# A mixture-of-experts loop: rows in blocks of 64 per expert, two blocks to a tile

### What does this kernel compute?

```python
xf = x.reshape(-1, d)                                # 2048 x 256
sel = jax.nn.sigmoid(xf @ expert_sel.T)              # 64 experts
sel_val, sel_idx = jax.lax.top_k(sel, N_HEADS)       # 4 of them for each row
gates = jnp.zeros((N, n_experts), dtype=x.dtype)
gates = gates.at[jnp.arange(N)[:, None], sel_idx].set(sel_val)
h = jnp.einsum('nd,kde->nke', xf, keys)              # keys 64 x 256 x 128
scores = jax.nn.relu(h) * gates[:, :, None]
out = jnp.einsum('nke,kev->nv', scores, values)      # values 64 x 128 x 256
```

### What was edited?

A block is 64 rows of one expert, and a tile holds two blocks, each with an expert of its own: 8192 / 64 + 64 = 192 blocks, 96 tiles. The first block's expert is addressed by TensorE where keys and values lie; the second block's keys and values are copied by ScalarE to `ksel` and `vsel`. The key product now has the rows as the stationary operand, 64 columns for each expert, and writes hidden rows untransposed to the upper and the lower 64 partitions; so TensorE has a further step that transposes them, and VectorE a further copy out of PSUM.

```diff
-MOE_TILES = BATCH * SEQ * TOPK // P + EXPERTS
+BLOCK = P // 2
+MOE_BLOCKS = BATCH * SEQ * TOPK // BLOCK + EXPERTS
+MOE_TILES = MOE_BLOCKS * BLOCK // P
...
+            def expert_of(n):
+
+                return pe.value_load(etile[0:1, bass.ds(2 * n, 1)], min_val=0, max_val=EXPERTS - 1)
+
             def tile_keys(n, s):
...
+                e = expert_of(n)
                 pe.wait_ge(s_xg, n + 1)
                 for k in range(KT):
-                    last = pe.matmul(sc[:, s % 2, 0:P], ksel[:, s % 4, HID * k:HID * (k + 1)], xgT[:, s % 2, P * k:P * (k + 1)],
-                                     start=k == 0, stop=k == KT - 1)
+                    pe.matmul(sc[0:BLOCK, s % 2, 0:HID], xgT[:, s % 2, P * k:P * k + BLOCK],
+                              keys[:, bass.ds(e, 1), HID * k:HID * (k + 1)].rearrange("p o d -> p (o d)"), start=k == 0, stop=k == KT - 1)
+                    last = pe.matmul(sc[BLOCK:P, s % 2, 0:HID], xgT[:, s % 2, P * k + BLOCK:P * (k + 1)],
+                                     ksel[:, s % 4, HID * k:HID * (k + 1)], start=k == 0, stop=k == KT - 1)
                 last.then_inc(s_f1, 1)
 
+            def hidden_T(n, s):
+
+                pe.wait_ge(s_h, n + 1)
+                pe.transpose(ps[2 + s % 2][:, 0:P], hid[:, s % 2, :], ident[:]).then_inc(s_th, 1)
+
             def tile_values(n, s):
 
-                if isinstance(n, int) and n == 0:
+                if n == 0:
                     pe.wait_ge(s_vals, 16)
-                e = pe.value_load(etile[0:1, bass.ds(n, 1)], min_val=0, max_val=EXPERTS - 1)
-                pe.wait_ge(s_h, n + 1)
-                pe.matmul(sc[:, 2 + s % 2, 0:DIM], hT[:, s % 2, :], vals[:, bass.ds(e, 1), :].rearrange("p o d -> p (o d)"),
-                          start=True, stop=True).then_inc(s_f2, 1)
-
-            for n in range(MOE_TILES + 2):
+                e = expert_of(n)
+                pe.wait_ge(s_vs, n + 1)
+                pe.wait_ge(s_ht, n + 1)
+                pe.matmul(sc[0:BLOCK, 2 + s % 2, 0:DIM], hT[:, s % 2, 0:BLOCK], vals[:, bass.ds(e, 1), :].rearrange("p o d -> p (o d)"),
+                          start=True, stop=True)
+                pe.matmul(sc[BLOCK:P, 2 + s % 2, 0:DIM], hT[:, s % 2, BLOCK:P], vsel[:, s % 4, :], start=True, stop=True).then_inc(s_f2, 1)
+
+            for n in range(MOE_TILES + 3):
                 if n < MOE_TILES:
                     tile_T(n, n, n // RING)
                 if 1 <= n <= MOE_TILES:
                     tile_keys(n - 1, n - 1)
-                if n >= 2:
-                    tile_values(n - 2, n - 2)
+                if 2 <= n <= MOE_TILES + 1:
+                    hidden_T(n - 2, n - 2)
+                if n >= 3:
+                    tile_values(n - 3, n - 3)
...
+            act.wait_ge(s_vals, 16)
+            def second_of(n):
+
+                return act.value_load(etile[0:1, bass.ds(2 * n + 1, 1)], min_val=0, max_val=EXPERTS - 1)
+
             def keys_of(n, s):
 
-                e = act.value_load(etile[0:1, bass.ds(n, 1)], min_val=0, max_val=EXPERTS - 1)
-                act.activation(ksel[:, s % 4, :], keys[:, bass.ds(e, 1), :].rearrange("p o d -> p (o d)"), ACT.Copy)
+                act.activation(ksel[:, s % 4, :], keys[:, bass.ds(second_of(n), 1), :].rearrange("p o d -> p (o d)"), ACT.Copy)
+
+            def vals_of(n, s):
+
+                act.activation(vsel[:, s % 4, :], vals[:, bass.ds(second_of(n), 1), :].rearrange("p o d -> p (o d)"), ACT.Copy).then_inc(s_vs, 1)
...
                     keys_of(it * 8 + (i + 1), i + 1)
+                    vals_of(it * 8 + i, i)
...
-                dve.tensor_scalar(hT[:, s % 2, :], sc[:, s % 2, 0:P], 0.0, None, ALU.max).then_inc(s_h, 1)
+                dve.tensor_scalar(hid[:, s % 2, :], sc[:, s % 2, 0:HID], 0.0, None, ALU.max).then_inc(s_h, 1)
...
+            def hidden_turned(n, s):
+
+                dve.wait_ge(s_th, n + 1)
+                dve.tensor_copy(hT[:, s % 2, :], ps[2 + s % 2][:, 0:P]).then_inc(s_ht, 1)
```

More of the change, by code:

```diff
@@ L243, in build_program @@
         ends = sb_in(m4, "ends", [EXPERTS, CHUNKS_X, 2])
-        iota_t = sb_in(m4, "iota_t", [EXPERTS, MOE_TILES])
+        iota_t = sb_in(m4, "iota_t", [EXPERTS, MOE_BLOCKS])
         iota_ee = sb_in(m4, "iota_ee", [EXPERTS, P])
         iota_j = sb_in(m4, "iota_j", [P, GROUP, TOPK])
-        owner = sb_in(m4, "owner", [EXPERTS, MOE_TILES])
+        owner = sb_in(m4, "owner", [EXPERTS, MOE_BLOCKS])
         gate = sb_in(m4, "gate", [P, ENTRIES])
@@ L255, in build_program @@
         xgT = sb_in(m3, "xgT", [P, 2, KT * P])
+        hid = sb_in(m3, "hid", [P, 2, HID])
         ksel = sb_in(m3, "ksel", [P, 4, KT * HID])
+        vsel = sb_in(m3, "vsel", [P, 4, DIM])
         hT = sb_in(m3, "hT", [P, 2, P])
         ysb = sb_in(m3, "ysb", [P, RING, DIM])
-        etile = sb_in(m3, "etile", [P, MOE_TILES], I32)
+        etile = sb_in(m3, "etile", [P, MOE_BLOCKS], I32)
         etile_f = sb_in(m3, "etile_f", [P, MOE_TILES])
@@ L297, in build_program @@
         s_t3 = sem("s_t3"); s_xg = sem("s_xg")
+        s_th = sem("s_th"); s_ht = sem("s_ht"); s_vs = sem("s_vs")
         s_dst = sem("s_dst"); s_dj = sem("s_dj")
@@ L994, in _ @@
             pe.wait_ge(s_own, 1)
-            pe.matmul(sc[:, 1, 0:MOE_TILES], iota_ee[:], owner[:], start=True, stop=True).then_inc(s_m, 1)
+            pe.matmul(sc[:, 1, 0:MOE_BLOCKS], iota_ee[:], owner[:], start=True, stop=True).then_inc(s_m, 1)
             pe.wait_ge(s_map, 1)
@@ L1003, in tile_T @@
                 last.then_inc(s_t3, 1)
+            def expert_of(n):
+                return pe.value_load(etile[0:1, bass.ds(2 * n, 1)], min_val=0, max_val=EXPERTS - 1)
             def tile_keys(n, s):
+                if n == 0:
+                    pe.wait_ge(s_keys, 16)
+                e = expert_of(n)
                 pe.wait_ge(s_xg, n + 1)
                 for k in range(KT):
-                    last = pe.matmul(sc[:, s % 2, 0:P], ksel[:, s % 4, HID * k:HID * (k + 1)], xgT[:, s % 2, P * k:P * (k + 1)],
-                                     start=k == 0, stop=k == KT - 1)
+                    pe.matmul(sc[0:BLOCK, s % 2, 0:HID], xgT[:, s % 2, P * k:P * k + BLOCK],
+                              keys[:, bass.ds(e, 1), HID * k:HID * (k + 1)].rearrange("p o d -> p (o d)"), start=k == 0, stop=k == KT - 1)
+                    last = pe.matmul(sc[BLOCK:P, s % 2, 0:HID], xgT[:, s % 2, P * k + BLOCK:P * (k + 1)],
+                                     ksel[:, s % 4, HID * k:HID * (k + 1)], start=k == 0, stop=k == KT - 1)
                 last.then_inc(s_f1, 1)
+            def hidden_T(n, s):
+                pe.wait_ge(s_h, n + 1)
+                pe.transpose(ps[2 + s % 2][:, 0:P], hid[:, s % 2, :], ident[:]).then_inc(s_th, 1)
             def tile_values(n, s):
-                if isinstance(n, int) and n == 0:
+                if n == 0:
                     pe.wait_ge(s_vals, 16)
-                e = pe.value_load(etile[0:1, bass.ds(n, 1)], min_val=0, max_val=EXPERTS - 1)
-                pe.wait_ge(s_h, n + 1)
-                pe.matmul(sc[:, 2 + s % 2, 0:DIM], hT[:, s % 2, :], vals[:, bass.ds(e, 1), :].rearrange("p o d -> p (o d)"),
-                          start=True, stop=True).then_inc(s_f2, 1)
-            for n in range(MOE_TILES + 2):
+                e = expert_of(n)
[5 more added lines that the diff above has]
+            for n in range(MOE_TILES + 3):
                 if n < MOE_TILES:
@@ L1331, in _ @@
                     keys_of(n + 1, n + 1)
+                vals_of(n, n)
             for i in range(TILES_IN):
@@ L1662, in tiles_used @@
                     dve.wait_ge(s_rk, k + 1)
-                then(dve.tensor_scalar(tiles_i[:, 0], counted, float(P - 1), None, ALU.add))
-                then(dve.tensor_scalar(tiles_i[:, 1], tiles_i[:, 0], P.bit_length() - 1, None, ALU.arith_shift_right))
+                then(dve.tensor_scalar(tiles_i[:, 0], counted, float(BLOCK - 1), None, ALU.add))
+                then(dve.tensor_scalar(tiles_i[:, 1], tiles_i[:, 0], BLOCK.bit_length() - 1, None, ALU.arith_shift_right))
                 dve.tensor_tensor(fresh_b[:], tiles_i[:, 1], had_b[:, k % 2, :], ALU.subtract).then_inc(s_fresh, 1)
@@ L1815, in _ @@
             dve.wait_ge(s_m, 1)
-            dve.tensor_copy(etile_f[:], sc[:, 1, 0:MOE_TILES])
-            do(dve.tensor_copy(etile[:], sc[:, 1, 0:MOE_TILES]))
+            for h in range(2):
+                rows = slice(BLOCK * h, BLOCK * (h + 1))
+                dve.tensor_copy(etile_f[rows, :], sc[rows, 1, 0:MOE_BLOCKS].rearrange("p (n h) -> p h n", h=2)[:, h, :])
+            do(dve.tensor_copy(etile[:], sc[:, 1, 0:MOE_BLOCKS]))
             dve.sem_inc(s_map, 1)
@@ L1846, in result @@
                 dve.tensor_copy(ysb[:, s % RING, :], sc[:, 2 + s % 2, 0:DIM]).then_inc(s_y, 1)
-            for n in range(MOE_TILES + 1):
+            def hidden_turned(n, s):
+                dve.wait_ge(s_th, n + 1)
+                dve.tensor_copy(hT[:, s % 2, :], ps[2 + s % 2][:, 0:P]).then_inc(s_ht, 1)
```

(11 more changed lines are left out.)

### What did one profiled run look like?

One profiled execution on the slowest core, in us unless ns is written; L12 is line 12 of the kernel. 1 busy time (PEld: TensorE's weight loads), 2 busy tenths in 40 slices (PEclk: granted clock), 3 DMA queues, 4 the chain that ended last, 5 costly groups with the idle time before them and its releaser, 6 DMA issues.

```text
span 1237.8 us, 20393 instructions
## 1 busy us (share of the span) xinstructions
PE 1051.9 (85%) x6208; PEld 655.0 (53%) x6208; DVE 719.7 (58%) x1580; ACT 602.9 (49%) x1369; POOL 534.5 (43%) x470
## 2 busy tenths in 40 slices
PE   7899999997899799999999979788888727998930
PEld 4455555553564355555555544444455516887830
DVE  7755675657460667565765533565668734666638
ACT  1565655654461265565655661365655204665620
POOL 3544654454260066445644400002023675777750
PEclk9899999998999899999999989898989658999975
DMA  7011101110100220111030011060010575655427
GB/s 259 2 49 49 46 2 48 48 48 1 48 1 0 95 70 2 48 48 48 0 118 1 1 50 44 1 272 37 1 36 35 199 266 159 187 176 180 136 85 273
DMA packets 60931, 97.95 MB, mean 79 GB/s; under 512 B 9707, under 2 KB 51513, under 8 KB 60224
## 3 DMA queue, kind: packets, MB, share of 16 engines
q1 hardware_dynamic: 49344, 77.91, 19.0%
q0 software_dynamic: 9216, 17.08, 3.9%
q10 hardware_dynamic: 2304, 2.10, 0.5%
HBM read 75.80 MB, written 45.88 MB: 98 GB/s over the span
## 4 chain that ended last, share of the span: by engine, by line
PE 63%; DVE 16%; issue 7%; DMA 5%; POOL 5%; ACT 4%; DVEq 0%; POOLq 0%; SPq 0%; ACTq 0%
PE scores L574 12%; PE bank L622 10%; PE bank L597 8%; PE scores L758 4%; PE bank L542 4%; PE bank L536 4%; DMA yg<-ysb,dest 4%; DVE nmax L1388 3%; DVE x L1860 2%; POOL xs L501 2%; PE bank L819 2%; PE scores L578 2%; POOL yg L523 2%; PE scores L1020 2%; PE bank L838 2%
## 5 line engine op out<-in xcount | busy, mean ns | idle before, releaser
L462 POOL TENSOR_TENSOR qk<-t 32x512 f32<-32x512 f32 x248 | 315.6, 1272 | 353.9 <-DVE t L1382 312.2
L1053 ACT ACTIVATE pt<-bank 128x512 f32<-128x512 f32 (+3 forms) x320 | 148.4, 505 | 203.7 <-PE bank L597 203.3
L1388 DVE TENSOR_REDUCE nmax<-scores 128x1 f32<-128x128 f32 (+7 forms) x256 | 183.3, 753 | 101.3 <-PE scores L578 100.5
L1045 ACT ACTIVATE probs<-scores,nmax 128x128 f32<-128x128 f32 (+7 forms) x256 | 188.2, 743 | 74.7 <-DVE nmax L1388 72.2
L597 PE MATMUL bank<-ident,probs 128*128 128x128 f32 x1152 | 169.4, 280 | 17.8 <-DVE pt L1395 9.8
L574 PE MATMUL scores<-qk 64*128 64x512 f32 (+3 forms) x768 | 165.8, 538 | 19.5 <-ACT probs L1045 10.7
L597 PEld LDWEIGHTS bank<-ident,probs 128*128 128x128 f32 x1152 | 130.2, 143 | 60.9 <-issue 28.4
L523 POOL DMA_INDIRECT yg<-ysb,dest x128 | 126.1, 985 | 47.8 <-issue 25.3
L622 PE MATMUL bank<-pt,v 128*64 128x512 f32 (+3 forms) x768 | 130.9, 490 | 0.0
L536 PE MATMUL bank<-xT,wbuf 128*128 128x512 f32 x256 | 121.1, 597 | 1.7 <-DVE xT L1497 1.6
L574 PEld LDWEIGHTS scores<-qk 64*128 64x128 f32 x768 | 66.0, 193 | 74.0 <-issue 51.9
(11 more groups left out here) (244 smaller groups left out, 1470.0 us busy)
## 6 DMA issues: line engine op xcount, KB each, us to landing
xs<-in_blank SPq DMA_DIRECT2D x16, 1056.0 KB, 7.6
x<-xs SPq DMA_DIRECT2D x128, 132.0 KB
vals<-yg SPq DMA_DIRECT2D x16, 512.0 KB, 10.4
wbuf<-in_wqkv SPq DMA_DIRECT2D x16, 384.0 KB, 3.2
xb<-in_x SPq DMA_DIRECT2D x2, 1024.0 KB, 7.4
x<-xb SPq DMA_DIRECT2D x2, 1024.0 KB, 4.5
yg<-ysb,dest POOLq DMA_INDIRECT x128, 2.4
out<-x ACTq DMA_DIRECT2D x16, 128.0 KB, 4.7
```

What stands on the lines that cost most here:

```text
L462: pool.tensor_tensor(qk[at:at + 32, u, PARTS[j] // 2, cols], t1[rows, j % 2], t2[rows, j % 2], ALU.add).then_inc(s_rot, 1)
L1045: act.activation(probs[:, n % PROBS, 0:(k + 1) * P], scores_of(k, hh), ACT.Exp, bias=nmax[:, n:n + 1], accum_out=rs[:, n:n + 1]).then_inc( ...
L1053: act.activation(turned(k, hh, c, n), turned_bank(idx, n), ACT.Copy).then_inc(s_ev["act"], 1)
L1388: dve.tensor_reduce(nmax[:, n:n + 1], scores_of(k, hh), axis=AX, op=ALU.max, negate=True).then_inc(s_mx, 1)
```

### How fast was the old version?

| | |
|---|---|
| median of 3 runs | 1238.46 us |
| the profiled execution: its own time | 1239.61 us |
| its span in the profile | 1237.8 us |
| TensorE busy | 1051.9 us (85%) |
| VectorE busy | 719.7 us (58%) |
| ScalarE busy | 602.9 us (49%) |
| GpSimd busy | 534.5 us (43%) |

### What did the forecast say?

ScalarE and TensorE were taken to bound the expert loop at about 1.8 us per tile: 173 us for 96 tiles plus some 2 us, against 165 us before, so plus 10 us: 1248 us, 8 times in 10 between 1208 and 1270.

### What happened to the run time?

New time over old: 1.0096, so slower.

The changed kernel takes 1250.3 us (median of 4 runs, 1247.03 to 1253.03) against 1238.44 us before (median of 4): 1.0096 times as long, with a 95% interval of 1.0071 to 1.0122. The profiled execution has a span of 1251.2 us, 13.4 us more than before. Of the 128 stores of results before, the first is issued at 1034.20 and the last at 1198.03 us; of the 96 after, at 1037.27 and 1211.79 us. So the stores' stretch grew by 10.7 us and begins 3.1 us later; what follows it lasts 39.8 us before and 39.4 us after.

The account below looks back on a forecast made before the run.

Parts of the forecast that it names:

- GpSimd's stores set the pace before: Expert loop: 128 indirect stores at 1.29 us take 165 us and set the end; 96 would need only 124 us.
- The pitch, the time from one tile to the next: Expert loop: ScalarE and TensorE, not GpSimd, set about 1.8 us per tile, 173 us for 96; break-even 1.70 us.
- TensorE needs 1.73 us: Expert loop, per tile: 0.8 + 0.6 for half-width keys and values, 0.22 for input transposes, 0.11 for the new transpose.
- ScalarE needs up to 1.92 us per tile: Expert loop: 1.15 us today plus a second copy and value load of 0.77 us, partly overlapped, taken as 1.8.
- A second value load, of the expert's number, on TensorE may stall it: Expert loop, TensorE: a possible stall beyond its 1.73 us per tile, given no size.
- The longer pipeline adds some 2 us: Expert loop: some 2 us on top of the 173 us for 96 tiles.
- The other side: Expert loop: TensorE halves overlap fully, ScalarE's loads hide, pitch 1.35 us, minus 33 us, 1205 us; faster by over 0.2%: 0.30.

### Why was the prediction right, and where its terms were not?

The time was forecast at 1248 us and measured at 1250.3; slower was held the likelier outcome, and it came. The main cause of the outcome: TensorE changes between full-width and half-width products four times per tile and loses about 0.15 us at each change, so that a turn of 1.18 us of passes lasts 1.80 us. 96 turns of 1.80 us (173 us) are longer than the 128 stores at 1.29 us (165 us) that set the pace before, and some turns are longer still, so that their mean is 1.85 us. Four more kernels show that it is the changes of width. With TensorE's loads of the experts' numbers left out (fixed experts) and nothing else changed, the turn stayed at 1.80 us and the kernel took 1246.4 us. With ScalarE's copy of the second values left out and nothing else changed, it was 1.80 us and 1245.63 us. Without TensorE's loads, the order of its steps alone, with the two transposing steps side by side and so two changes of width in place of four, took the time from 1246.4 to 1226.84 us. With that order and both left out, the turn was 1.49 us and the kernel took 1217.8 us.

Point by point:

- *GpSimd's stores set the pace before, and 96 of them would need only 124 us.* Right. Afterwards GpSimd waits: 64.6 us for VectorE's results between 1040 and 1190 us.
- *The pitch, the time from one tile to the next, becomes about 1.8 us, 173 us for 96 tiles.* Right in size: 1.80 us in an undisturbed turn, 1.84 us on average from the first store to the last.
- *TensorE needs 1.73 us, because short half-width pairs gain little: 0.10 us for a pass of 128 columns, 0.15 us for one of 256.* This step failed, in two ways that cancelled. The halves overlap fully: a pair of 128 columns takes 0.11 us and one of 256 columns 0.21 us, so that the passes sum to 1.18 us, not 1.73. And the changes of width, which the sum did not have at all, add 0.62 us. The rates had been read from a group of attention as busy time over count. That counts the modelled end of each short burst of pipelined matmuls: by the same reading the first block's key products of the changed kernel cost 53.0 / 325 = 0.16 us each, where the timeline shows a pair, one of each block, every 0.11 us. The trace of the kernel before had the right price: in its attention from 71.86 to 73.15 us the weight loads of the half-width products of 512 columns come in pairs every 0.43 us (71.86, 72.30, 72.72, 73.15), 0.11 us for a pair of 128 columns.
- *ScalarE needs up to 1.92 us per tile, I take 1.8, and with TensorE it sets the pitch.* This failed as well. Without its copy of the second values the turn stayed at 1.80 us; and when TensorE was made faster, by the new order without its loads, ScalarE's full turn, both loads and all three copies, took 1.46 us where it did not wait for TensorE. The 0.34 us of idle time that the changed kernel has ahead of the key copy are not all work: in that faster kernel the key copy started 0.50 us after the start of the copy of the rows, not 0.72. It is not the speed of TensorE as such that decides this: in the fastest kernel, where ScalarE waited for TensorE's transposes before that copy, it was 0.73 us again.
- *A second value load, of the expert's number, on TensorE may stall it.* It does, but little in this order: without both loads the time was 3.9 us less, and the long turns (up to 2.41 us) were gone. They were gone as well with the loads in place and ScalarE's copy of the second values left out, so the loads alone do not make them. The four gaps did not change in either.
- *The longer pipeline adds some 2 us.* The first store came 3.1 us later.
- *The other side: full overlap on TensorE at 1.21 us, ScalarE hidden, a time of 1205 us.* Its first condition held as said (1.18 us), its second in part (ScalarE's turn came down to 1.46 us, not to the 1.35 of that pitch). What stood against it was the changes of width, which neither side of the prediction had.

The number was thus right by luck, a coincidence of two errors on TensorE: 0.55 us too much for the passes and 0.62 us too little for the changes of width. A reader who had taken full overlap for granted would have forecast 1205 us and been wrong by 45 us.

How the value loads interact with the order is shown only in part. In the new order, with the loads, the kernel took 1264.36 us; without them 1226.84 us. So they cost 37.5 us there and 3.9 us in the old order. In the new order without ScalarE's copy of the second values, a step from keys to values lasted 0.79 us with the loads, its data ready, and 0.49 us without them: the idle time there is due to the loads, or to the addressing by the loaded number, which was left out with them. That the hidden rows' transpose and the gaps around it had covered the load before is argued, not shown. Loading each expert's number once, turns ahead, so that the new order keeps its gain with the true experts, was not tried. Nor was the old order with both TensorE's loads and ScalarE's copy left out, from which the fastest kernel would differ by the order alone.

The Trainium skill, "TensorEngine Tiling (Array Packing)", Restrictions and Gotchas (Gotcha 2), says that column tiling and the transpose mode for float32 exclude each other, by which transposes in that mode could not be made half-width to save the last two changes; no run here shows it.

### What carries over to other kernels?

Half-width products for two experts beside each other are worth their passes, but count the places where TensorE goes between full and half width, and put the steps of one width side by side: here each place cost 0.15 us, as much as one to two passes of 128 columns. After such a reordering look at what stands between two steps that now touch, for a value load, by which the engine fetches a number that it addresses with, can come to light there: two of them cost 3.9 us here in one order and 37.5 us in the other. Read the cost of a pipelined matmul from one start to the next, not as a group's busy time over its count.

### What did the hardware show that was not expected?

- A change of width costs TensorE about 0.15 us in either direction (0.62 us for four, 0.31 us for two per turn), and weights for the new width are not loaded ahead of it (1082.09, 1082.68 and 1082.94 us, each the start of its own step); between two half-width steps they are (loaded at 1085.00, used at 1085.11 us).
- Two half-width passes of 128 columns, started 0.01 us apart, repeat every 0.11 us, the pace of one full-width pass.
- A turn of ScalarE that looked full at 1.78 of 1.80 us went down to 1.46 us where TensorE was faster and ScalarE did not wait for it. Idle time marked as issue ahead of a copy whose address is loaded is not all a fixed cost: the copy came 0.50 us after the start of the one before it there, and 0.72 and 0.73 us after it in the changed and in the fastest kernel.
- Two loads of an expert's number per tile on TensorE, with the addressing by them, cost 3.9 us in one order of the steps and 37.5 us in another.
